# Windowed attention: probabilities stream past padded value blocks instead of serving as weights

### What is the reference?

```python
scores = einsum('bhqd,bhkd->bhqk', q, k) / sqrt(8)          # 16 heads of 8 features
band   = abs(idx[:, None] - idx[None, :]) <= 16
attn   = softmax(where(band, scores, -inf), axis=-1)
out    = einsum('bhqk,bhkd->bhqd', attn, v)                 # joined to 128 features
return residual + einsum('bld,ed->ble', out, w_out)
```

### What does the change do?

`v2` holds, for each head, 32 columns of weights of which 8 are that head's values and 24 are zeros, so that head `4t+g` writes feature rows 8g to 8g+7 of the 32 partitions of column set `t`. The probabilities, 96 to 112 columns of them, are now the moving operand. A second set of matmuls with a block of ones gives the softmax sums, repeated over the 8 features. There are 20 matmuls in a group (5 for each of 4 column sets) where there were 12. The result comes out as [feature, query]; transpose and copy fall away, `reciprocal` works on 96 to 112 elements a partition instead of 16. The zeros of `v2` are written once by VectorE at the start; two fills of `prob_hi` and `prob_lo` by GpSimd are gone.

```diff
-        v2 = sb("v2", [P, 2, NW, H, V1 + HD], BF16)
+        v2 = sb("v2", [P, 2, NW, 4, VT], BF16)
+        one_of = sb("one_of", [P, G * 5 * HD], BF16)
-        rden = sb("rden", [P, G, 4])
-        ao = sb("ao", [P, D])
-        ao_t = sb("ao_t", [P, L])
+        rden = sb("rden", [P, P])
+        ao_t = sb("ao_t", [P, 2, L])
...
+        num_ps, den_ps = avbank[:, 0:P], avbank[:, 384:512]
...
+        def value_block(par, w, t, g, part):
+            return v2[:, par, w, t, 8 * HD * g + part:8 * HD * g + part + 4 * HD]
...
+            dve.memset(v2[:, :, :, :, :].bitcast(F32), 0.0).then_inc(v_zero, 1)
...
-                ch.link(dve.reciprocal(rden[:, :, :], av[:, :, :, HD]))
-                dve.wait_ge(ao_turned, win)
-                dve.tensor_tensor(ao[:, :].rearrange("p (t i d) -> p i t d", t=4, i=G), av[:, :, :, 0:HD],
-                                  bc(rden[:, :, :], 3, HD), ALU.mult).then_inc(ao_ready, 1)
+                ch.link(dve.reciprocal(rden[:, 0:NQ[w]], den_ps[:, 0:NQ[w]]))
+                dve.tensor_tensor(ao_t[:, par, lo:hi], num_ps[:, 0:NQ[w]], rden[:, 0:NQ[w]], ALU.mult).then_inc(ao_ready, 1)
...
-            def keep_turned(win, w):
-                lo, hi = QLO[w], QLO[w + 1]
-                act.wait_ge(ao_turned, win + 1)
-                nc.scalar.copy(ao_t[:, lo:hi], ao_ps[:, 0:NQ[w]]).then_inc(ao_copied, 1)
...
-                for t in range(4):
-                    hi, lo = (x[:, g, t * NQ[w]:t * NQ[w] + P] for x in (prob_hi, prob_lo))
-                    v = v2[:, par, w, 4 * t + g, :]
-                    pe.matmul(av[:, g, t, :], hi, v[:, 0:V1], start=True, stop=True)
-                    pe.matmul(av[:, g, t, 0:HD], hi, v[:, V1:V1 + HD], start=False, stop=True, skip_group_check=True)
-                    ins = pe.matmul(av[:, g, t, :], lo, v[:, 0:V1], start=False, stop=True, skip_group_check=True)
+                nq = NQ[w]
+                ones = one_of[:, 4 * HD * g:4 * HD * g + 4 * HD]
+                for dst, part, x in ((num_ps, 0, prob_hi), (num_ps, 4 * HD, prob_hi), (num_ps, 0, prob_lo),
+                                     (den_ps, None, prob_hi), (den_ps, None, prob_lo)):
+                    for t in range(4):
+                        ins = pe.matmul(dst[32 * t:32 * t + 32, 0:nq],
+                                        ones if part is None else value_block(par, w, t, g, part),
+                                        x[:, g, t * nq:(t + 1) * nq],
+                                        start=g == 0 and x is prob_hi and part == 0, stop=True,
+                                        skip_group_check=True, tile_position=(0, 32 * t))
...
-            def turn_out(win):
-                pe.wait_ge(ao_ready, win + 1)
-                pe.transpose(ao_ps, ao[:, :], ident).then_inc(ao_turned, 1)
...
-                    if before:
-                        turn_out(win - 1)
```

More of the change, by code:

```diff
@@ L34 @@
 NQ = [QLO[w + 1] - QLO[w] for w in range(NW)]
-V1 = HD + 1
+VG, VT = 9 * HD, 4 * 9 * HD
 EPS = 1e-5
@@ L285, in program @@
         xbank = pb("xbank")
-        av = avbank[:, 0:H * V1].rearrange("p (i t v) -> p i t v", i=G, t=4)
+        num_ps, den_ps = avbank[:, 0:P], avbank[:, 384:512]
         lg_ps = avbank[:, 192:192 + T * E0].rearrange("p (t e) -> p t e", t=T)
@@ L292, in program @@
         nm_ps = xbank[0:H, 256:384]
-        ao_ps = xbank[:, 384:512]
         rank_ps = xbank[:, 0:T * E0].rearrange("p (t e) -> p t e", t=T)
@@ L310, in program @@
          xhat_ready, xhat_turned, xn_ready, proj_ready, half_ready, stack_ready, v_ready, v_copied,
-         s_ready, max_done, nm_ready, nm_split, st_ready, exp_done, av_ready, ao_ready, ao_turned,
-         ao_copied, o_ready, y_ready, var2_ready, rstd2_ready, x1_ready, x1_turned, x1_copied, x1_kept, x1_high, x1_low,
+         s_ready, max_done, nm_ready, nm_split, st_ready, exp_done, av_ready, ao_ready, v_zero,
+         o_ready, y_ready, var2_ready, rstd2_ready, x1_ready, x1_turned, x1_copied, x1_kept, x1_high, x1_low,
          stored, keys_ready, wc_ready, gamma_ready, decay_ready, expd_ready,
@@ L319, in program @@
                 "xhat_ready xhat_turned xn_ready proj_ready half_ready stack_ready v_ready v_copied "
-                "s_ready max_done nm_ready nm_split st_ready exp_done av_ready ao_ready ao_turned "
-                "ao_copied o_ready y_ready var2_ready rstd2_ready x1_ready x1_turned x1_copied x1_kept x1_high x1_low "
+                "s_ready max_done nm_ready nm_split st_ready exp_done av_ready ao_ready v_zero "
+                "o_ready y_ready var2_ready rstd2_ready x1_ready x1_turned x1_copied x1_kept x1_high x1_low "
                 "stored keys_ready wc_ready gamma_ready decay_ready expd_ready "
@@ L349, in program, with value_at @@
         x_tiles = x_in.rearrange("b (t p) d -> p (b t) d", p=P)
+        def value_at(par, w, part):
+            return v2[:, par, w, :, :].rearrange("p t (g x) -> p t g x", g=G)[:, :, :, part:part + HD]
+        def value_block(par, w, t, g, part):
+            return v2[:, par, w, t, 8 * HD * g + part:8 * HD * g + part + 4 * HD]
         def more_groups(eng, n):
@@ L527, in _ @@
             pool.memset(nm_t[:, :], 0.0)
-            pool.memset(prob_hi[:, :, :], 1.0)
-            pool.memset(prob_lo[:, :, :], 0.0)
+            pool.memset(one_of[:, :].rearrange("p (g x) -> p g x", g=G)[:, :, HD:5 * HD], 0.0)
             for n in range(2):
@@ L538, in _ @@
             pool.memset(ones_f[:, :], 1.0)
-            pool.memset(v2[:, :, :, :, HD:V1], 1.0).then_inc(init_done, 1)
+            pool.memset(one_of[:, :].rearrange("p (g x) -> p g x", g=G)[:, :, 0:HD], 1.0).then_inc(init_done, 1)
             pool.wait_ge(loaded, 16 * LOADS)
@@ L711, in value_low @@
                         at = (w % 4) * P
-                        ins = dve.tensor_tensor(v2[:, par, w, :, V1:V1 + HD],
-                                                bank[:, at:at + P].rearrange("p (h d) -> p h d", h=H),
-                                                v2[:, par, w, :, 0:HD], ALU.subtract)
+                        ins = dve.tensor_tensor(value_at(par, w, 4 * HD),
+                                                bank[:, at:at + P].rearrange("p (t g d) -> p t g d", t=4, g=G),
+                                                value_at(par, w, 0), ALU.subtract)
                     ins.then_inc(v_copied, 1)
@@ L732, in split_max, with divide @@
                 dve.tensor_tensor(nm_t[32:32 + H, :], nm_ps, nm_t[0:H, :], ALU.subtract).then_inc(nm_split, 1)
-            def divide(win, beside=None):
+            def divide(win, w, par, beside=None):
+                lo, hi = QLO[w], QLO[w + 1]
                 dve.wait_ge(av_ready, win + 1)
@@ L976, in normalise @@
                 if kept:
-                    dve.wait_ge(x1_kept, b - 1)
+                    dve.wait_ge(x1_kept, b)
                 dve.wait_ge(scattered[par], 16 * T * K0 * i)
@@ L1000, in body @@
                             beside = lambda: take_ranks(0, b - 2, rk_ps)
-                        divide(win - 1, beside)
+                        divide(win - 1, (w - 1) % NW, par if w > 0 else 1 - par, beside)
                     if w == 2 and prev:
@@ L1064, in _ @@
             over_attention(dve, body, ch, DVE_STEPS)
-            divide(B * NW - 1, lambda: take_ranks(0, B - 2, rk_ps))
+            divide(B * NW - 1, NW - 1, 1, lambda: take_ranks(0, B - 2, rk_ps))
             weigh(0, B - 2)
@@ L1109, in values @@
                 for w in range(4):
-                    ins = nc.scalar.copy(v2[:, par, w, :, 0:HD],
-                                         proj[1][:, w * P:w * P + P].rearrange("p (h d) -> p h d", h=H))
+                    ins = nc.scalar.copy(value_at(par, w, 0),
+                                         proj[1][:, w * P:w * P + P].rearrange("p (t g d) -> p t g d", t=4, g=G))
                 ins.then_inc(v_high, 1)
                 act.wait_ge(v_ready, 2 * b + 2)
-                nc.scalar.copy(v2[:, par, 4, :, 0:HD],
-                               proj[0][:, 0:P].rearrange("p (h d) -> p h d", h=H)).then_inc(v_high, 1)
-            def keep_turned(win, w):
-                lo, hi = QLO[w], QLO[w + 1]
-                act.wait_ge(ao_turned, win + 1)
-                nc.scalar.copy(ao_t[:, lo:hi], ao_ps[:, 0:NQ[w]]).then_inc(ao_copied, 1)
+                nc.scalar.copy(value_at(par, 4, 0),
+                               proj[0][:, 0:P].rearrange("p (t g d) -> p t g d", t=4, g=G)).then_inc(v_high, 1)
             def probs(win, w, g):
@@ L1161, in body @@
                     probs(win, w, 1)
-                    if w > 0 or prev:
-                        keep_turned(win - 1, (w - 1) % NW)
                     if w in (0, 1, 3) and nxt:
@@ L1255, in linear_body @@
                                    w_raw[:, at % 2, :]).then_inc(hi_done, 1)
+            act.wait_ge(v_zero, 1)
             nc.scalar.activation(dexp[:, :], dec[:, 0:1], ACT.Exp, scale=-1.0).then_inc(gamma_ready, 1)
@@ L1269, in _ @@
```

(25 more changed lines are left out.)

### What does the profiler show before the change?

The page is one execution under the profiler, slowest core; times in us unless marked ns, Lnnn a source line. Parts: engine busy times, 40 slices in busy tenths (PEclk is TensorE's granted clock), DMA queues, the critical chain, the costliest instruction groups (busy, mean ns, idle before and its releaser), DMA issues.

```text
span 1315.5 us, 31574 instructions
## 1 busy us (share of the span) xinstructions
PE 883.9 (67%) x9689; PEld 653.2 (50%) x9767; DVE 811.2 (62%) x2366; ACT 539.0 (41%) x1318; POOL 637.0 (48%) x629
## 2 busy tenths in 40 slices
PE   4888788788878830687878888365445517999900
PEld 1455455455445520576767666343333416888800
DVE  3677877777787541355655556467656534666656
ACT  2555554555555320344544444122122114666600
POOL 2233465565756666255555545325554552455511
PEclk9889887786988655799999999766565657999955
DMA  4000011111111112322322222213222122322232
GB/s 148 18 17 26 27 48 34 35 46 34 48 36 37 46 43 95 69 59 57 65 63 60 67 63 64 78 43 111 87 74 72 57 76 55 61 57 54 47 117 82
DMA packets 133077, 78.12 MB, mean 59 GB/s; under 512 B 101666, under 2 KB 114121, under 8 KB 132992
## 3 DMA queue, kind: packets, MB, share of 16 engines
q1 hardware_dynamic: 119104, 50.35, 15.5%
q0 software_dynamic: 13312, 25.31, 6.1%
q10 hardware_dynamic: 576, 1.34, 0.3%
HBM read 31.71 MB, written 32.63 MB: 49 GB/s over the span
## 4 chain that ended last, share of the span: by engine, by line
PE 37%; issue 23%; POOL 15%; DVE 9%; ACT 6%; another core or an unknown queue 4%; SPq 2%; DMA 2%; ACTq 1%; POOLq 0%; DVEq 0%
POOL xs L585 8%; PE avbank L1509 5%; PE proj L1509 5%; PE proj L1305 4%; POOL prob_lo L550 3%; PE t L1490 2%; PE s L1488 2%; PE s L1490 2%; PE t L1489 2%; PE s L1489 2%; PE t L1488 2%; ACT act_out L1211 2%; PE t L1349 2%; POOL w_lo L610 1%
## 5 line engine op out<-in xcount | busy, mean ns | idle before, releaser
L632 POOL DMA_INDIRECT yt<-ysb,to_now x224 | 234.4, 1046 | 246.0 <-ACT ysb L1198 185.0
L585 POOL DMA_INDIRECT xs<-x1p,sidx x192 | 193.3, 1007 | 57.2 <-issue 51.6
L550 POOL TENSOR_TENSOR prob_lo<-prob,prob_hi 128x384 bf16<-128x384 f32 (+1 forms) x80 | 78.9, 986 | 179.7 <-ACT prob_hi L1128 179.2
L865 DVE CAST h_hi<-act_out 128x512 bf16<-128x512 f32 x152 | 71.7, 471 | 147.5 <-ACT act_out L1211 112.4
L1127 ACT ACTIVATE prob<-t 128x384 f32<-128x384 f32 (+1 forms) x160 | 82.5, 516 | 102.0 <-PE t L1349 89.9
L720 DVE TENSOR_REDUCE nm<-s 128x4 f32<-128x512 f32 x160 | 106.1, 685 | 26.6 <-PE s L1328 24.8
L1488 PE MATMUL s<-xt,w_hi 128*128 128x256 bf16 x296 | 83.5, 282 | 51.2 <-DMA xt<-xs 41.1
L866 DVE TENSOR_TENSOR h_lo<-act_out,h_hi 128x512 bf16<-128x512 f32 x152 | 107.1, 705 | 5.2
L1509 PE MATMUL avbank<-w_hi,h_hi 128*128 x448 | 85.3, 222 | 7.0 <-issue 3.7
L1509 PE MATMUL proj<-w_hi,h_hi 128*128 x448 | 83.4, 222 | 6.4 <-DVE h_lo L866 2.9
L1489 PE MATMUL s<-xt,w_hi 128*128 128x256 bf16 x296 | 83.4, 282 | 5.5 <-issue 5.5
(11 more groups left out here) (216 smaller groups left out, 2578.6 us busy)
## 6 DMA issues: line engine op xcount, KB each, us to landing
w_raw<-w_all SPq DMA_DIRECT2D x56, 256.0 KB
gat<-yt SPq DMA_DIRECT2D x8, 1024.0 KB
gat<-yt SPq DMA_DIRECT2D x8, 512.0 KB, 3.8
yt<-ysb,to_now POOLq DMA_INDIRECT x224
xs<-tail_rows SPq DMA_DIRECT2D x24, 129.0 KB
xs<-x1p,sidx POOLq DMA_INDIRECT x192
out<-ow SPq DMA_DIRECT2D x8, 256.0 KB, 2.3
xt<-xs SPq DMA_TRANSPOSE x112
```

The costliest lines, as they stand in the source:

```text
L550: pool.tensor_tensor(prob_lo[:, g, 0:width], prob[:, g % 2, 0:width], prob_hi[:, g, 0:width], ALU.subtract).then_inc(low_odd, 1)
L585: pool.indirect_dma_start(out=xs[n][:, :], out_offset=bass.IndirectOffsetOnAxis(sidx[:, par, at:at + 1], 0), in_=x1p[:, par, t, k, :], in_ ...
L632: pool.indirect_dma_start(out=yt[n][:, :], out_offset=bass.IndirectOffsetOnAxis(to_now[:, u, s:s + 1], 0), in_=ysb[:, u, s, :], in_offset= ...
```

### How fast was the old version?

| | before |
|---|---|
| median of 3 (lowest to highest) | 1314.77 us (1312.77 to 1318.05) |
| profiled execution: its own time, span | 1317.32 us, 1315.5 us |
| busy over the span: PE, DVE, ACT, POOL | 67%, 62%, 41%, 48% |
| chain that ended last, by engine | PE 37%, issue 23%, POOL 15%, DVE 9%, ACT 6% |
| one sequence of the attention, 234 to 291 us, 57 us: PE, DVE, ACT, POOL busy | 44.7, 43.2, 29.1, 33.6 us |
| granted TensorE clock in that stretch | 0.82 |

### What happened to the run time?

The kernel now needs 0.58% more time.

The changed kernel takes 1326.75 us, median of 30 runs (1320.31 to 1332.69). The kernel before takes 1319.88 us in the 30 runs beside them (1311.88 to 1330.52); its first three, known ahead of the prediction, had a median of 1314.77. The ratio is 1.0058, 95% interval 1.0041 to 1.0075: 0.58% slower, 7.7 us (the two medians stand 6.9 us apart). The profiled execution has a span of 1329.0 us against 1315.5.

What follows compares the result with a forecast made beforehand. No attention engine is full (TensorE busy 45, VectorE 43 of 57 us a sequence); a ring of waits bounds the loop. TensorE -7, VectorE +5, last window's transpose and copy -1 make -3 us: 1312 us, range 1293 to 1337.

Steps and rivals of the forecast that it cites:

- The failed step: Attention, TensorE: 80 new matmuls at 17 ns take 1.4 us a window against 1.3, about 0.1 us more.
- The reciprocal: Attention, VectorE: reciprocal about 0.75 us instead of 0.25; with a slightly cheaper multiply, 0.47 us a window, 19 us in all.
- The quarter: Share of VectorE's 19 us in the attention taken to reach the end: +5 us.
- The transpose and the copy: Attention: transpose 0.2 us of TensorE's queue a window; ScalarE's 0.26 us copy mostly hidden; -1 us for the last window.
- The wait that was called gone: TensorE's wait for VectorE ahead of the attention's fp32 transpose: 5.5 us over 21 windows, 0.26 us each, gone.
- half of the engine's net saving: TensorE in the attention is freed of 0.35 us a window, 14 us in all; half reaches the end, -7 us.
- The smaller way to the slow side: Attention, VectorE: the longer reciprocal, ahead of two maxima and a low part, is passed on whole: 1327 us.
- The stronger one: Attention, TensorE: column sets do not overlap, 3.6 us a window instead of 1.3; half of 92 us reaches the end, 1360 us.

### Why was the prediction wrong?

The change made the kernel 0.58% slower (interval 0.41% to 0.75%), 1326.75 us, where 1312 us and no change that matters were forecast; the time lies in the range, on its slow side. Two costs outweigh one gain, and one of the costs was missed: the new form of the matmuls, 20 on four column sets in place of 12 at full width, +0.67% (0.26 to 1.08). The longer reciprocal adds 0.37% (0.08 to 0.66), and dropping the transpose and the copy takes off 0.46% (0.12 to 0.80). At the end of the program the forecast had +2, +5 and -10 us for the three; +8.8, +4.9 and -6.1 us were measured. Each is the difference between two kernels on the way from old to new, so the three add up by themselves, and another order of the steps could share them out differently.

- **The failed step: the price of the new matmuls.** It was said that 80 matmuls at the pace of the score matmuls, 17 ns, take 1.4 us a window against 1.3, so that the form costs next to nothing (0.1 us, 4 us in all, half of it at the end). The pace at 2.4 GHz was even better, 10 ns. But the changed kernel with transpose and copy put back ran at ratio 1.0104, and the kernel before with an extra reciprocal of 63 elements at 1.0037. They differ in the form of the matmuls: 0.67% or 8.8 us. The estimate multiplied a pace, read at 2.4 GHz, by a count. It had no term for three things:
  - What stands around the stream. At 2.4 GHz the pauses before and after a pair of groups (40 matmuls, 24 in the old form) are 136 ns each where they were 42 and 26 behind full-width matmuls, so a pair takes 675 ns in place of 664 although it streams in 403 in place of 596. Behind the score matmuls on row sets the old form had paused 146 ns too, and the new one gains, 683 ns against 768. In all this comes to nothing.
  - The lower clock. At 1.2 GHz the old form's pair takes 760 ns and the new one's 1131, and about a quarter of the new pairs ran there, some 8 us of TensorE's time by estimate.
  - Stops inside the stream. TensorE stopped 17 times in mid-group with nothing to wait for, 9.4 us, against once before; with the transposes back it was 47 times, 24.5 us.

  That pairs at the lower clock and the gaps are what the 8.8 us consist of is the reading of the traces, and no run parts them. The gaps don't reach the end one for one: with VectorE's layer norm moved ahead of the reciprocal there were 28 of them, 14.5 us, in a kernel faster than the changed one. What is shown is that the number of matmuls matters: with 4 of the 20 in a group left out, everything else kept, the kernel took 1303.14 us, ratio 0.9938.
- **The reciprocal: right in size and in what reaches the end.** 6 ns an element gave 0.75 us and 19 us in all, a quarter of it at the end, +5 us. Measured: 0.754 and 0.851 us, 21.6 us more in all (the 0.75 us had left out that two of five windows have 112 elements), and the kernel before with 19.7 us of extra reciprocal was 0.37%, 4.9 us slower. The quarter was a guess that came true within a wide interval, 1 to 9 us. The Trainium skill (VectorE: DVE Perf Modes, First, the fixed hardware budget) says that the reciprocal repeats its divide steps with a count of 8. The slope here, (851 - 754) / 16 = 6.1 ns an element, is about six times the multiply's in the same windows, (274 - 257) / 16 = 1.1 ns; the count itself no run here shows. Its price in the new form may be higher: the changed kernel with a 16-element reciprocal ended its attention 12.0 us sooner, in one execution.
- **The transpose and the copy: less than forecast, within the noise.** 0.2 us of queue and 0.26 us of waiting a window were to be saved on TensorE, half of it at the end, about 9 us, and 1 us for the last window. Putting both back cost 0.46%, 6.1 us.
- **The wait that was called gone moved in part.** Some 10 of the 14 us to be freed on TensorE were its wait for VectorE ahead of the transpose. In the third window of a sequence TensorE next waits for VectorE again, for the layer norm's x1. Over seven sequences the two waits were 4.8 and 12.8 us; with the transpose gone the second alone was 23.8 us. With the transpose back, and the long reciprocal kept, it was 11.7 us. TensorE's busy time did fall, by 12.6 us, and the time rose: taking half of the engine's net saving for the end had no ground in where its parts lie.
- **The smaller way to the slow side**, the longer reciprocal passed on whole, 1327 us (its own terms give 1326), gives the measured time, but not for its reason: a quarter of it was passed on, not all. The stronger one, column sets that do not overlap, did not happen: 40 loads in 0.4 us.
- **A place where the delay can be cut.** TensorE waits in the third window for a layer norm that stood behind the reciprocal in VectorE's order. With the norm moved ahead, the same work ran at ratio 1.0016, 0.42% less, and the wait fell from 23.8 to 13.5 us. Whether the same move would help the kernel before was not tried, so it does not show where the loss came about.

Still open is what makes the gaps. The changed kernel has 1240 weight loads and matmuls more, its DMA queue for instructions moved 1.00 MB against 0.85, and with 640 matmuls and their loads fewer there were 7 gaps; that fits a supply of instructions that can't follow a stream of one load and one matmul in 10 ns. Four of the 17 gaps, at 227, 289, 347 and 405 us, stand one sequence apart at one place of the program, near the 36th of a pair's 40 matmuls, which speaks for the stream and against chance meetings with other traffic. Against a supply held up by that DMA queue speaks that only 4 of the 17 gaps overlap one of its packets. Nothing here settles it: the run with the norm moved had more gaps with the same instructions, and the run meant to add instructions alone did not carry them.

### What carries over to other kernels?

Price a new shape of matmul by the whole block from the last matmul of another shape ahead of it to the first behind it, at both levels of the clock, and look for idle marked "issue" in its middle, not by the pace inside. When work is turned so that it comes out by feature, count the elements a partition of every operation behind it: a reciprocal grew from 16 to 96 elements and tripled its time while the multiply stayed. Before a wait is counted as saved, look at what the engine waits for next: it may only wait there longer. When one engine's operation grows, see what stands right behind it in its order and who waits for that; here the move of one block brought 0.42%.

### What did the runs show of the hardware?

- Matmuls on four column sets by turns, each with its weight load, started every 10 ns at 2.4 GHz with 96 columns (40 in 403 ns) and every 12 ns with 112 (462 ns); at 1.2 GHz 40 took 709 and 824 ns.
- Full-width matmuls with 8 or 9 columns, each with its weight load, started every 26 ns at 2.4 GHz and every 28 ns at 1.2 GHz (24 in 596 and 653 ns): half the clock cost them a tenth.
- Going from full-width matmuls to column sets left 136 ns between starts, and 136 ns going back, against 42 and 26 ns between full-width matmuls (211 and 211 against 80 and 27 at 1.2 GHz). Going from row sets to full width left 146 ns, from row sets to column sets 144.
- A reciprocal took 178 ns for 4 elements a partition, 252 for 16, 550 for 63, 754 for 96 and 851 for 112.
- TensorE stopped in the middle of a group with no semaphore to wait for, often for 0.70 to 0.72 us, up to three such stops within 4 us (309 to 313 us of the run with the transposes back). Stops of that length inside the value matmuls came with the column sets alone.
